# The reset gate's recurrent product of a 128-step recurrence cut in two for its first 40 steps

### What does this kernel compute?

```python
def step(h, xs):
    xzt, xrt, xht = xs
    z = jax.nn.sigmoid(xzt + h @ U_z + vz)
    r = jax.nn.sigmoid(xrt + h @ U_r + vr)
    hh = jnp.tanh(xht + r * h @ U + vh)
    h_new = (1.0 - z) * h + z * hh
    return (h_new, h_new)
...
_, out_t = jax.lax.scan(step, h0, xs)
```

```python
sh = _gelu(jnp.einsum('td,sdh->sth', xf, sW1) + sb1[:, None, :])
shared = jnp.einsum('sth,shd->std', sh, sW2) + sb2[:, None, :]
shared = shared.mean(axis=0)
```

### Which lines change?

For steps 1 to 39 the reset gate's product with the state becomes two products that are added in PSUM: `kept` times the weights scaled by -0.5 (`uk`, made once), and `zhh` times the weights. The first waits for `kept`, the second for `zhh`; the update gate's product still waits for `h`. A shared unit's first product now lies in odd halves throughout in chunks 1 to 4 of the schedule and the units of chunk 3 run on into chunk 5; the second product follows three halves later instead of two for as long as the half lies in chunks 0 to 4, so it lies in even halves. The targets for unread matmuls become 5 in odd halves (7 before), and in even halves the target of 3 counts the extra product as 2.

```diff
-                at[2 * STEPS * (c + 1) + (3, 5, 7, 9, 10, 11, 13, 15)[q]] = u
+                at[2 * STEPS * (c + 1) + 3 + 2 * q] = u
...
+APART_HALF = 2 * STEPS * 5
...
-            if self.first_slot[nxt] + (2 if at < 2 * STEPS * NCH else BEHIND) <= at:
+            if self.first_slot[nxt] + (2 if APART_HALF <= at < 2 * STEPS * NCH else BEHIND) <= at:
...
+APART = 5 * STEPS
...
                     if hf == 0:
-                        pe.wait_ge(h_ready, n + 1)
-                        pe.matmul(half(bank[0], 0)[:, ts], uh[:, P:2 * P], last, start=False, stop=False, skip_group_check=True).then_inc(r_acc, 1)
+                        if 1 <= n < APART:
+                            pe.wait_ge(kept_ready, n)
+                            if n == 1:
+                                pe.wait_ge(uk_ready, 1)
+                            pe.matmul(half(bank[0], 0)[:, ts], uk, kept[:], start=False, stop=False, skip_group_check=True)
+                            pe.wait_ge(zhh_ready, n)
+                            pe.matmul(half(bank[0], 0)[:, ts], uh[:, P:2 * P], zhh[:], start=False, stop=False, skip_group_check=True).then_inc(r_acc, 1)
+                            pe.wait_ge(h_ready, n + 1)
+                        else:
+                            pe.wait_ge(h_ready, n + 1)
+                            pe.matmul(half(bank[0], 0)[:, ts], uh[:, P:2 * P], last, start=False, stop=False, skip_group_check=True).then_inc(r_acc, 1)
...
-                        done, now = 0, PLAN.chunk_half[s]
+                        done, now = (2 if PLAN.scan[s][1] == 0 and PLAN.scan[s][0] < APART else 0), PLAN.chunk_half[s]
...
-                        keep_clock(turn, (7 if now[1] % 2 else 3) - done)
+                        keep_clock(turn, ((5, 3) if now[0] < APART // STEPS else (7, 3))[1 - now[1] % 2] - done)
...
                     if hf == 0:
+                        dve.wait_ge(h_ready, n + 1)
                         dve.wait_ge(r_tanh, n + 1)
...
+                dve.wait_ge(uh_scaled, 1)
+                dve.tensor_scalar(uk, uh[:, P:2 * P], -0.5, None, ALU.mult).then_inc(uk_ready, 1)
```

More of the change, by code:

```diff
@@ L444, in phase_scan @@
         rbb = sb("rbb", [P, E])
+        uk = sb("uk", [P, P])[:]
         lg = sb("lg", [P, CT * E])
@@ L510, in phase_scan @@
         ident_ready = sem("ident_ready"); v_acc = sem("v_acc0"); identr_ready = sem("identr_ready"); cond_kept = sem("cond_kept")
-        wx_split = sem("wx_split"); uh_scaled = sem("uh_scaled"); v_step = sem("v_step"); vec_step = sem("vec_step")
+        wx_split = sem("wx_split"); uh_scaled = sem("uh_scaled"); uk_ready = sem("uk_ready"); v_step = sem("v_step"); vec_step = sem("vec_step")
         w_hi_act = sem("w_hi_act"); w_lo_dve = sem("w_lo_dve")
```

### What did one profiled run look like?

One profiled execution on the slowest core, in us unless ns is written; L12 is line 12 of the kernel. 1 busy time (PEld: TensorE's weight loads), 2 busy tenths in 40 slices (PEclk: granted clock), 3 DMA queues, 4 the chain that ended last, 5 costly groups with the idle time before them and its releaser, 6 DMA issues. The chain is left out here.

```text
span 800.7 us, 15778 instructions
## 1 busy us (share of the span) xinstructions
PE 687.2 (86%) x4463; PEld 594.3 (74%) x4463; DVE 435.9 (54%) x2159; ACT 410.8 (51%) x1194; POOL 316.0 (39%) x351
## 2 busy tenths in 40 slices
PE   7999999999999999988996999888898895899400
PEld 7878888888888888877996777677787774799400
DVE  3555556666666666654441544645455452554188
ACT  3344444444455544534664466636656652566365
POOL 1021122233333333333554233314645644455492
PEclk9999999999999999989998899969999997999855
DMA  9800022333333333346541711354564463664163
GB/s 290 265 21 21 15 74 91 113 111 126 121 127 126 120 120 119 111 136 202 168 135 38 232 51 54 99 183 144 175 202 140 162 218 132 198 204 158 45 184 92
DMA packets 98903, 106.59 MB, mean 133 GB/s; under 512 B 20131, under 2 KB 75881, under 8 KB 98689
## 3 DMA queue, kind: packets, MB, share of 16 engines
q1 hardware_dynamic: 84512, 85.96, 33.1%
q0 software_dynamic: 9216, 16.94, 6.7%
q10 hardware_dynamic: 5088, 2.68, 1.2%
HBM read 33.89 MB, written 23.23 MB: 71 GB/s over the span
## 5 line engine op out<-in xcount | busy, mean ns | idle before, releaser
L751 POOL DMA_INDIRECT moe_out<-staged,tag_to x80 | 77.9, 973 | 135.2 <-DVE staged L1146 115.5
L741 POOL DMA_INDIRECT moe_rows<-raw,pos_all x64 | 62.7, 980 | 150.0 <-DVE pos_all L1225 103.4
L1953 ACT ACTIVATE g_f<-bank,dbb 128x256 f32<-128x256 f32 x128 | 60.1, 474 | 82.3 <-PE bank L405 80.0
L1643 POOL DMA_INDIRECT slot_rows<-arena,pos x64 | 62.9, 983 | 80.7 <-DVE pos L2134 46.9
L981 ACT ACTIVATE tr<-bank 128x32 f32<-128x32 f32 x128 | 25.3, 198 | 121.6 <-PE bank L791 121.6
L872 PE MATMUL bank<-g_f,dw 128*128 128x256 f32 x256 | 80.0, 395 | 0.0
L872 PE MATMUL bank<-g_f,w_all 128*128 128x256 f32 (+2 forms) x256 | 75.5, 378 | 0.0
L1004 ACT ACTIVATE g_f<-bank,db 128x256 f32<-128x256 f32 x128 | 60.4, 472 | 26.4 <-PE bank L405 26.0
L1657 POOL DMA_INDIRECT result_rows<-arena x50 | 48.9, 978 | 57.1 <-DVE arena L2223 46.4
L1004 ACT ACTIVATE g_f<-bank,vecT 128x256 f32<-128x256 f32 (+2 forms) x128 | 58.8, 460 | 17.1 <-PE bank L405 16.9
L1080 DVE SCALAR_TENSOR_TENSOR zhh<-tz,hh 128x32 f32<-128x32 f32 x128 | 24.5, 192 | 70.6 <-ACT hh L986 70.6
(11 more groups left out here) (332 smaller groups left out, 2104.0 us busy)
## 6 DMA issues: line engine op xcount, KB each, us to landing
dw<-w_all SPq DMA_DIRECT2D x32, 512.0 KB
dw<-w_all SPq DMA_DIRECT2D x32, 256.0 KB
w_all<-w_all SPq DMA_DIRECT2D x16, 512.0 KB, 3.0
hs_hi<-w_all SPq DMA_DIRECT2D x16, 512.0 KB, 3.1
staged<-moe_rows SPq DMA_DIRECT2D x40, 130.0 KB, 2.3
arena<-slot_rows SPq DMA_DIRECT2D x40, 130.0 KB, 2.2
arena<-moe_out SPq DMA_DIRECT2D x16, 256.0 KB
w_all<-w_all SPq DMA_DIRECT2D x16, 256.0 KB
```

What stands on the lines that cost most here:

```text
L741: gp.indirect_dma_start(out=moe_rows, out_offset=bass.IndirectOffsetOnAxis(ap=pos_all[:, i:i + 1], axis=0), in_=hrow[c % 2][:, o // TOPK, ...
L751: gp.indirect_dma_start(out=moe_out, out_offset=bass.IndirectOffsetOnAxis(ap=tag_to[:, i:i + 1], axis=0), in_=yrow[j % YR][:, k * P:(k + 1 ...
L1643: gp.indirect_dma_start(out=slots, out_offset=bass.IndirectOffsetOnAxis(ap=pos_all[:, i:i + 1], axis=0), in_=hrow[:, o // TOPK, o % TOPK, ...
L1953: act.activation(gf(u), src, ACT.Silu, bias=bias_of(j, hb)).then_inc(silu_done, 1)
```

### How long did it take before?

| | |
|---|---|
| median of 3 runs | 804.8 us (796.19 to 817.84) |
| profiled execution | 802.9 us, span 800.7 us |
| TensorE busy, whole span | 687.2 us (86%) |
| VectorE busy, whole span | 435.9 us (54%) |
| ScalarE busy, whole span | 410.8 us (51%) |
| TensorE busy, 75 to 92 us | 16.65 of 17.00 us, granted clock 1.00 |
| VectorE busy, 75 to 92 us | 10.12 us |
| ScalarE busy, 75 to 92 us | 8.44 us |

### What was expected?

It took a serial TensorE, ScalarE and VectorE loop (2.4 us a step on average), with TensorE full in odd halves, as the bound. Gains of 2 to 3 us less some 3 us of collisions gave 803 us, 8 in 10 between 794 and 811.

### Did it help?

The kernel now needs 2.2% more time.

The changed kernel takes 819.34 us (median of 10 runs, 815.71 to 822.52) against 804.59 us before (10 runs, 796.19 to 817.84). By these medians the ratio is 1.0183. The ratio of 1.0224, with a 95% interval of 1.0183 to 1.0264, leaves out the three slower runs of the kernel before (816.83 to 817.84 us). So the change is slower by some 2%, and on which side of 2% is left open; a small gain was forecast. The profiled execution of the changed kernel took 832.77 us, 13 us more than the median and more than any of the ten timed runs, so its trace shows more of the effect than they had.

The account below looks back on a forecast made before the run.

Parts of the forecast that it names:

- strongest way to a slower end: Whole kernel: the new collisions cost their full size while the odd halves gain nothing, ending at 808 us.
- TensorE fills the odd halves: Odd halves, rh product to next reset product: TensorE is already full, 1.17 us after against 1.15 before, so no shorter.
- extra kept product: Odd halves: the added reset product with kept takes 0.24 us on TensorE, estimated by the z product behind the r product.
- The collisions: Chunks' half 2 and last even half: moved units meet other work, about 0.4 us each, together some 3 us back.
- The gelu: Half 2 of chunks 2 to 4: gelu queues behind the weight conversion ahead of the loop's tanh, about 0.4 us each.
- A chunk's last step: Last even half, four chunks: a second product (0.46 us) shares it with five input matmuls, about 0.4 us lost each.
- The sum at full clock: Whole kernel: 2 to 3 us gained less some 3 us of collisions, near zero, given as 1 to 2 us gained.

### Why was the prediction wrong?

The prediction was a gain of 1 to 2 us, 803 us, with 8 chances in 10 for 794 to 811 us; the kernel took 819.34 us against 804.59, slower by some 2% and outside the range.

**The main cause is TensorE's clock.** The engine starts at its 1.2 GHz level in every trace, and its work in the first chunks bears on when it rises to 2.4 GHz. In the trace of the kernel before that was at about 24 us. In the changed kernel's profiled run it was at 102 us: until then a 256-column matmul came every 0.21 us, afterwards every 0.12 us. Chunks 1 and 2 took 31.6 and 32.2 us instead of 19.0 and 19.3, and step 40 came 29.3 us late, of 29.9 us by which the profiled spans differ. The other runs lost some 15 us; how long each stayed at the lower level is not in any trace. That the clock is the cause, and not a companion, is shown by adding work: the changed kernel with its old targets for unread matmuls took a median of 822.05 us (three of four runs over 821 us, one at 799.76), and with up to eight more of them a step in the first four steps it took 805.38 us, none of ten runs above 810.45.

**The step that failed** is one that the prediction never took. It counted the unread matmuls only as room on TensorE, and took a step's durations from rows at 2.4 GHz for all 39 steps. The helper that issues them is called `keep_clock`, and the change cuts them from ten to six in a step of chunk 0. With the lower targets alone the kernel took 826.76 us against 801.78 (ratio 1.0362), and all four runs took over 823. The prediction's strongest way to a slower end, collisions at full cost with no gain in the odd halves, ended at 808 us and left the clock out as well.

**The lower targets and the split product both hold the clock down, the split product less surely.** With the split product alone, and all unread matmuls kept, the median was 817.43 us against 804.32. Its ten runs went from 802.13 to 827.12 us: four were as fast as the kernel before, and five took over 820 us, which none of 25 runs of the kernel before did. At 1.2 GHz a step of chunk 0 then takes 3.84 us instead of 3.41 for the same ten unread matmuls. The two parts don't add: the whole change (819.34 us) is no slower than its lower targets alone. What TensorE did per step of chunk 0 in the traces of six kernels, at the lower level but for the last row:

| kernel | step of chunk 0 | unread matmuls in it | rise in the trace | median |
|---|---|---|---|---|
| before | 3.41 us | 10 | about 24 us | 804.59 us |
| split product alone | 3.84 us | 10 | about 75 us | 817.43 us |
| lower targets alone | 2.90 us | 6 | about 59 us, falls again at 73 us | 826.76 us |
| the whole change | 3.33 us | 6 | 102 us | 819.34 us |
| the change, old targets | 3.84 us | 10 | 64 us | 822.05 us |
| the change, old targets in chunk 0 alone | 2.27 us, at 2.4 GHz | 10 | 13 us, falls again at 37 us | 822.89 us |

The trace is one run of each kernel. The last two rows and the split product alone have the same matmuls in chunk 0, and the clock rose at 64, 13 and 75 us: the work makes a late rise more or less likely, and what else decides it is left open. Restoring the unread matmuls is not enough either: in chunk 0 alone it brought an early rise in the trace, but with the lower targets behind it the clock was down again from 37 to about 57 us.

In the page's busy time the slow stretches can't be told from good ones: TensorE was busy in 20.00 of the 20.00 us from 60 to 80 us in the changed kernel at 1.2 GHz, and in 16.65 of 17.00 us from 75 to 92 us in the kernel before at 2.4 GHz. The Trainium skill ("TensorE: Matmul & The Clock Gate", "What's actually happening") says that "the default state is throttled, and activity releases the throttle". The runs agree with that, in that adding wide work took away the runs of over 821 us, three of four without it and none of ten with it. The same page of the Trainium skill ("Wait — 56ns, not 53.3ns?") gives a start-to-start of N / 1.2 GHz for a cold array, by which 256 columns are an estimated 0.213 us; the traces agree, with 0.21.

**That TensorE fills the odd halves** was right, and its size was off. The forecast was 1.17 us from the rh product to the next reset product, so no gain over 1.15; at 2.4 GHz it took 1.04, with a first product and two unread matmuls in the half, and 1.03 to 1.06 in the like halves of chunk 3. The term that was mis-sized is the extra kept product: put at 0.24 us, it held up the next product by 0.14. With the old targets left in, the odd halves were longer: 19.9 to 20.1 us a chunk at 2.4 GHz instead of about 18.9. So the lower targets are what makes the split pay at the higher level, and they are the surest way to lose that level.

**The collisions** were seen rightly, and one was sized too high. The gelu did queue behind the weight conversion in half 2, but the step took 2.12 us in chunks 3 and 4 where it had taken 2.41 and 2.42, and steps without that collision took 2.03; the forecast was 0.4 us of loss. A chunk's last step, with a second product more in its even half, was forecast to lose 0.4 us. With the units moved alone it lost 0.13 us (3.02 us against 2.89), and so it did in chunk 4 of the changed kernel, which is followed by a step that isn't split. In chunk 3, where the extra kept product comes on top of an odd half already full of input matmuls, it took 3.23 us and lost 0.34. With the units moved alone the kernel took 799.43 us against 804.32, so the moved units are not what costs the time.

**The sum at full clock** was near, partly by luck. Chunks 3 and 4 took 18.93 and 18.73 us instead of 19.29 and 19.38, 1.0 us gained on two chunks, or an estimated 2.5 us on five if the others gained as much. The forecast's own terms don't give its 1 to 2 us: a gain of 2 to 3 us less collisions of 2.8 us (three of 0.4 and four of 0.4) is between 0.2 us gained and 0.8 lost. That the gain at 2.4 GHz came out near 2 us is owed to odd halves that gained more and a gelu that cost less than the terms said, and the clock that it needs was not left in place.

### What carries over to other kernels?

A matmul that nobody reads can be the most valuable one near a kernel's start: before cutting such work, or diluting it with small matmuls, ask what it does to the clock and not what it costs in its half. Price a step at both levels of the clock (here 3.6 us for most steps of chunk 2 at 1.2 GHz, and 2.0 to 2.4 us for most of chunks 3 and 4 at 2.4), and read the level from the spacing of one form of matmul. If the loop is worth tightening, raise the clock first, with a short dense burst, and leave enough behind it to hold the level. No run here had the burst and the lower targets together, so a kernel that keeps the gain at 2.4 GHz has not been shown. Take more than one trace, or many times, before saying when the clock rises.

### What did the runs show of the hardware that was not expected?

- TensorE stayed at 1.2 GHz for over 90 us of work while the profile showed it busy nearly all the time (20.00 of 20.00 us, 60 to 80 us and 80 to 100 us).
- The granted clock does not show a slow stretch that begins with the kernel. Windows view of the changed kernel, where the two rows have the same 1.00 and 87 and 143 matmuls:

```profile
80.00:100.00 20.00, 20.00 (x87) 18.83 (x86) 7.80 (x39) 6.11 (x24) 3.90 (x4) 1.00 0.07 21
100.00:120.00 20.00, 19.64 (x143) 17.60 (x142) 11.10 (x61) 8.96 (x36) 3.89 (x4) 1.00 0.04 11
```

- The clock fell without any long wait of TensorE. Ahead of the fall at 73 us with the lower targets alone it was busy for 11.02 of 12.00 us (60 to 72 us), its longest wait from 60 us on 0.29 us; ahead of the one at 37 us, 10.84 of 12.00 us. From 60 to 72 us in the kernel before, where the clock stayed up, it was busy for 11.84 of 12.00 us.
- The moment of the rise is not fixed by the program. With the same matmuls in chunk 0 it lay at 13, 64 and 75 us in the traces of three kernels. Ten runs of the split product alone gave 802 to 805 us four times and 814 to 827 us six times, and 25 runs of the kernel before, beside them, gave 798 to 807 us 16 times and 814 to 818 us nine times. That a late rise is also behind the second group of the kernel before is likely, but no trace of such a run was taken.
